# First batch loaded in four transfers and normalised by VectorE; instruction orders and PSUM banks anew

### What is the reference?

```python
xn = layernorm(x)                          # x: 4 batches x 1024 tokens x 256
# state space block, for each batch
x_inner, z = split(xn @ W_in.T)            # 512 channels each
x_conv = silu(conv4(x_inner) + conv_b)     # 4 taps along the tokens
h = scan(h -> 0.95 * h + x_conv)           # along the tokens
s_C = (x_conv @ W_x.T)[..., 16:]
y = h * (s_C @ exp(B_log).T) * silu(z)
attn = layernorm(xn + y @ W_out.T) * ln_g + ln_b
# second branch: tokens and weight rounded to a 6-bit float grid in blocks of 32
ffn = quantised(xn) @ quantised(ffn_weight).T + ffn_bias
out = x + attn + ffn
```

### Which lines change?

Batch 0 comes in by four transfers of two tiles each in place of two of four tiles. Its normalisation (eight instructions, one a tile) goes from ScalarE's `activation` to VectorE's `tensor_scalar`, with a semaphore of its own, and all that waited for it goes through `wait_xn`. The lists of calls of GpSimd, ScalarE, TensorE and VectorE are in another order for all four batches, and every bank table has other entries. Of the 56 warming transposes at the start 30 stay and 26 go to after `z_half(0, 1)`. In the diff below, of the lists only the head is shown.

```diff
@@ banks (all tables changed)
-        X_AT = [[5, 3, 0, 5], [5, 3, 3, 0], [0, 2, 0, 2], [5, 3, 5, 3]]
-        Z_AT = [[2, 0, 2, 0], [0, 3, 3, 0], [4, 5, 2, 2], [3, 5, 2, 2]]
+        X_AT = [[3, 5, 0, 3], [5, 0, 5, 0], [0, 5, 0, 2], [0, 5, 0, 5]]
+        Z_AT = [[5, 1, 3, 0], [3, 3, 5, 3], [2, 5, 2, 5], [3, 2, 0, 5]]
...
@@ SyncE
-            for g in range(2):
-                sp.dma_start(x_of(0)[:, tiles(g), :], x_tiles(0, g * HT, HT)).then_inc(in0_loaded[g], 16)
+            for i in range(4):
+                sp.dma_start(x_of(0)[:, 2 * i:2 * i + 2, :], x_tiles(0, 2 * i, 2)).then_inc(in0_loaded[i], 16)
@@ new helper
+        def wait_xn(eng, b, n):
+            if b == 0:
+                eng.wait_ge(xn0_ready, n)
+            elif b > 0:
+                eng.wait_ge(xn_ready, NT * (b - 1) + n)
@@ GpSimd, head of the list
             rstd_1(0, 0)
             rstd_1(0, 1)
             prepare_b()
+            make_bias()
             w_in_low()
             conv_tap0(0, 0)
-            dequantise(0, 0)
             conv_tap0(0, 1)
+            conv_tap0(0, 2)
             rstd_1(1, 0)
-            conv_tap0(0, 2)
-            rstd_1(1, 1)
             gate(0, 0)
-            make_bias()
             conv_tap0(0, 3)
             gate(0, 1)
+            rstd_1(1, 1)
             gate(0, 2)
+            dequantise(0, 0)
...
@@ ScalarE, head of the list
-            normalise(0, 0)
-            normalise(0, 1)
             xn_high(0, 0)
+            w_in_high()
             xn_high(0, 1)
             b_exponential()
-            w_in_high()
             mask_b()
...
@@ TensorE, head of the list
             warm(30)
-            warm(26)
             t_norm(0, 0)
             t_norm(0, 1)
             pe.wait_ge(xn_lo_ready, 1)
             x_half(0, 0)
+            x_half(0, 1)
             pe.wait_ge(xn_lo_ready, 2)
-            x_half(0, 1)
             x_half(0, 2)
             pe.wait_ge(tap1_done, 1)
             x_half(0, 3)
...
             z_half(0, 1)
             pe.wait_ge(sz_ready, 1)
+            warm(26)
+            pe.wait_ge(tap1_done, 4)
             z_half(0, 2)
...
@@ VectorE, new function
+            def normalise_first(g):
+                dve.wait_ge(nmr1_ready, g + 1)
+                for t in range(g * HT, (g + 1) * HT):
+                    dve.tensor_scalar(xn_of(0)[:, t, :], x_of(0)[:, t, :], rstd1[:, t:t + 1], nmr1[:, t:t + 1],
+                                      ALU.mult, ALU.add).then_inc(xn0_ready, 1)
@@ VectorE, head of the list
             mean_var(0, 1)
+            normalise_first(0)
             ffn_amax()
+            normalise_first(1)
             w_in_split()
+            xn_low(0, 0)
+            ffn_scale()
             block_max(0, 0)
-            ffn_scale()
-            block_scale(0, 0)
-            xn_low(0, 0)
             ffn_round()
             xn_low(0, 1)
+            block_scale(0, 0)
             ffn_error()
-            block_max(0, 1)
             ffn_step()
-            block_inverse(0, 0)
             token_stats(1, 0)
             token_stats(1, 1)
-            block_scale(0, 1)
+            conv_tap2(0, 0)
             aggregate(1, 0)
-            conv_tap2(0, 0)
             ffn_tie()
+            mean_var(1, 0)
             conv_tap1(0, 0)
+            conv_tap2(0, 1)
+            aggregate(1, 1)
+            conv_tap1(0, 1)
+            token_stats(2, 0)
+            conv_tap2(0, 2)
             ffn_tie_step()
-            aggregate(1, 1)
-            quantise(0, 0)
-            conv_tap2(0, 1)
...
```

More of the change, by code:

```diff
@@ L167, in build @@
         sinv = cbank[:, 3 * nbn:4 * nbn]
-        in0_loaded = [sem(f"in0_loaded{i}") for i in range(2)]
+        in0_loaded = [sem(f"in0_loaded{i}") for i in range(4)]
         x_loaded = sem("x_loaded")
@@ L218, in build @@
         xn_ready = sem("xn_ready")
+        xn0_ready = sem("xn0_ready")
         amax_done = sem("amax_done")
@@ L818, in _ @@
             square(1, 2)
-            silu_z(2, 2)
+            square(1, 3)
+            silu_z(2, 3)
             s_high(2)
-            silu_z(2, 3)
             xn_high(3, 0)
+            square(1, 4)
+            square(1, 5)
             normalise(3, 1)
+            xd_high(2, 0)
+            y_high(2, 0)
             xn_high(3, 1)
-            square(1, 3)
-            xd_high(2, 0)
-            moments(1, 0)
+            xd_high(2, 1)
+            y_high(2, 1)
             tap_3(3, 0)
             tap_0(3, 0)
-            y_high(2, 0)
-            square(1, 4)
-            y_high(2, 1)
+            moments(1, 0)
+            y_high(2, 2)
             tap_3(3, 1)
             tap_0(3, 1)
-            y_high(2, 2)
+            silu_z(3, 0)
+            tap_3(3, 2)
+            tap_0(3, 2)
             y_high(2, 3)
+            square(1, 6)
             silu_x(3, 0)
[L838 to L841, removed]
             square(1, 7)
-            silu_z(3, 0)
-            tap_0(3, 2)
+            moments(1, 1)
+            norm_2(1, 0)
             tap_3(3, 3)
-            moments(1, 1)
             tap_0(3, 3)
+            square(2, 0)
+            square(2, 1)
             silu_x(3, 1)
-            square(2, 0)
             silu_x(3, 2)
@@ L1036, in _ @@
             x_half(1, 0)
-            pe.wait_ge(y_ready, 2)
-            cb_product(0, 2)
+            w_ffn_transposes()
+            pe.wait_ge(y_ready, 3)
+            x_half(1, 1)
             pe.wait_ge(xd_lo_ready, 1)
             cb_product(0, 3)
-            pe.wait_ge(y_ready, 3)
-            x_half(1, 1)
+            pe.wait_ge(tap1_done, 5)
+            x_half(1, 2)
             pe.wait_ge(w_ffn_lo_ready, 1)
+            out_ffn(0, 0)
+            pe.wait_ge(tap1_done, 6)
+            x_half(1, 3)
             pe.wait_ge(y_ready, 4)
             z_half(1, 0)
-            out_ffn(0, 0)
-            pe.wait_ge(tap1_done, 5)
+            pe.wait_ge(tap1_done, 7)
             out_ffn(0, 1)
             out_ffn(0, 2)
+            out_y(0, 0)
             pe.wait_ge(sz_ready, 5)
-            t_deq(0, 1)
[L1052 to L1055, removed]
-            pe.wait_ge(xd_lo_ready, 2)
[L1057 to L1064, removed]
-            pe.wait_ge(sz_ready, 6)
-            z_half(1, 2)
+            z_half(1, 1)
+            out_y(0, 1)
+            out_y(0, 2)
+            pe.wait_ge(tap1_done, 8)
+            out_ffn(0, 3)
+            pe.wait_ge(taken, 1)
+            t_deq(0, 1)
+            out_y(0, 3)
+            pe.wait_ge(taken, 3)
+            z_half(1, 2)
+            pe.wait_ge(sz_ready, 6)
+            out_ffn(0, 4)
+            pe.wait_ge(xd_lo_ready, 2)
+            out_ffn(0, 5)
             out_y(0, 4)
-            pe.wait_ge(tap1_done, 8)
+            pe.wait_ge(taken, 4)
+            t_norm(2, 0)
+            out_y(0, 5)
+            pe.wait_ge(taken, 5)
             z_half(1, 3)
-            pe.wait_ge(taken, 4)
-            out_ffn(0, 5)
+            pe.wait_ge(sz_ready, 7)
+            out_ffn(0, 6)
             s_product(1)
-            pe.wait_ge(sz_ready, 7)
-            t_norm(2, 0)
-            pe.wait_ge(sz_ready, 8)
-            out_ffn(0, 6)
-            out_y(0, 5)
             out_y(0, 6)
@@ L1127, in _ @@
+            out_y(1, 3)
+            pe.wait_ge(tap1_done, 12)
+            z_half(2, 2)
+            pe.wait_ge(xd_lo_ready, 4)
             z_half(2, 3)
             pe.wait_ge(taken, 12)
+            s_product(2)
+            out_ffn(1, 4)
             out_ffn(1, 5)
-            pe.wait_ge(s_lo_ready, 3)
+            out_y(1, 4)
+            pe.wait_ge(sz_ready, 11)
             t_norm(3, 0)
             pe.wait_ge(sz_ready, 12)
+            out_ffn(1, 6)
+            pe.wait_ge(taken, 13)
             cb_product(2, 0)
-            pe.wait_ge(taken, 13)
+            out_y(1, 5)
@@ L1135, in _ @@
+            out_y(1, 6)
+            pe.wait_ge(s_lo_ready, 3)
+            pe.wait_ge(xn_lo_ready, 7)
+            t_deq(2, 0)
+            pe.wait_ge(taken, 14)
+            out_ffn(1, 7)
+            pe.wait_ge(y_ready, 9)
             cb_product(2, 1)
-            out_y(1, 5)
-            pe.wait_ge(y_ready, 9)
-            out_ffn(1, 6)
-            pe.wait_ge(xn_lo_ready, 7)
+            out_y(1, 7)
+            pe.wait_ge(y_ready, 10)
+            pe.wait_ge(taken, 15)
             t_norm(3, 1)
-            out_y(1, 6)
@@ L1247, in token_stats @@
                 for t in range(g * HT, (g + 1) * HT):
+                    if b == 0 and t % HT == 2:
+                        dve.wait_ge(in0_loaded[2 * g + 1], 16)
                     dve.bn_stats(bn6[:, t, :], x_of(b)[:, t, :]).then_inc(bn_done, 1)
@@ L1486, in _ @@
+            s_low(0)
+            quantise(0, 0)
+            token_stats(2, 1)
+            y_product(0, 0)
+            mean_var(2, 0)
             ffn_unscale()
+            y_product(0, 1)
             xn_low(1, 0)
+            xn_low(1, 1)
+            y_product(0, 2)
             w_out_sums()
-            s_low(0)
-            quantise(0, 1)
-            y_product(0, 0)
```

(145 more changed lines are left out.)

369 lines of the change are left out of this document (170 added, 199 removed).

### What does the profiler show before the change?

How to read it: one execution, slowest core, us unless ns; L and a number is a source line. 1 busy time by engine, 2 the same in 40 slices (tenths; PEclk the granted TensorE clock), 3 DMA queues, 4 the chain that set the end, 5 groups by cost and what they waited for, 6 DMA issues and landing times.

```text
span 223.3 us, 3592 instructions
## 1 busy us (share of the span) xinstructions
PE 201.2 (90%) x1276; PEld 168.5 (75%) x1276; DVE 198.8 (89%) x274; ACT 148.4 (66%) x243; POOL 176.7 (79%) x117
## 2 busy tenths in 40 slices
PE   7759679859999999999999999999999999986990
PEld 7648458526699888786689986896889969776990
DVE  2899999999988999798999899789988999877784
ACT  2399679767865688377979852649958754374731
POOL 1406699879999778878799959969999988489493
PEclk9999999999999999999999999999999999999997
DMA  6995100000000000003200220000000002200045
GB/s 209 275 330 167 47 0 0 1 0 3 0 0 4 0 0 0 3 1 99 89 3 1 94 97 0 0 3 0 0 0 3 1 0 97 91 5 0 22 169 188
DMA packets 10809, 11.18 MB, mean 50 GB/s; under 512 B 680, under 2 KB 10152, under 8 KB 10792
## 3 DMA queue, kind: packets, MB, share of 16 engines
q1 hardware_dynamic: 9520, 9.96, 13.7%
q10 hardware_dynamic: 1272, 0.99, 1.6%
HBM read 6.76 MB, written 4.19 MB: 49 GB/s over the span
## 4 chain that ended last, share of the span: by engine, by line
PE 61%; DVE 16%; ACT 7%; issue 6%; POOL 6%; DMA 2%; POOLq 0%; DVEq 0%; ACTq 0%
PE work L896 13%; PE work L897 12%; PE work L898 12%; PE work L987 6%; PE work L992 6%; PE work L988 5%; PE work L892 4%; ACT rows L641 3%; DVE xc L1307 3%; PE work L952 2%; DVE bn L1248 2%; DVE hy_rows L1345 2%; DVE y_lo L1349 2%; DVE xn_lo L1297 2%; POOL xc L384 2%
## 5 line engine op out<-in xcount | busy, mean ns | idle before, releaser
L896 PE MATMUL work<-xn_hi,w_in_lo 128*128 128x512 f32 x128 | 51.4, 402 | 6.3 <-DVE xc L1307 3.4
L897 PE MATMUL work<-xn_lo,w_in_hi 128*128 128x512 f32 x128 | 50.1, 391 | 0.0
L898 PE MATMUL work<-xn_hi,w_in_hi 128*128 128x512 f32 x128 | 49.9, 390 | 0.0
L1307 DVE SCALAR_TENSOR_TENSOR xc<-work,cw,xc 128x1023 f32<-128x1023 f32 (+1 forms) x32 | 40.4, 1271 | 2.4 <-ACT tap L677 2.1
L391 POOL TENSOR_TENSOR hy_rows<-hy_rows,sz 128x1024 f32<-128x1024 f32 x16 | 32.0, 1999 | 8.5 <-ACT sz L684 5.9
L1334 DVE TENSOR_TENSOR_SCAN hy_rows<-cbank,xc 128x1024 f32<-128x1024 f32 x16 | 36.3, 2276 | 0.4 <-ACT xc L688 0.4
L384 POOL TENSOR_TENSOR xc<-xc,tap 128x1021 f32<-128x1021 f32 x16 | 32.6, 2036 | 4.5 <-DVE xc L1307 4.3
L896 PEld LDWEIGHTS work<-xn_hi,w_in_lo 128*128 128x128 f32 x128 | 24.0, 188 | 15.3 <-DVE xc L1307 4.3
L987 PE MATMUL work<-w_out_lo,y_hi 128*128 128x256 f32 x128 | 32.0, 284 | 0.0
L988 PE MATMUL work<-w_out_hi,y_hi 128*128 128x256 f32 x128 | 31.4, 280 | 0.0
L670 ACT ACTIVATE xc<-work,cb,cw 128x1024 f32<-128x1024 f32 x16 | 19.3, 1206 | 13.7 <-PE work L898 13.7
(11 more groups left out here) (94 smaller groups left out, 463.6 us busy)
## 6 DMA issues: line engine op xcount, KB each, us to landing
y<-rows SPq DMA_DIRECT2D x7, 512.0 KB, 2.9
rows<-L_attn_x SPq DMA_DIRECT2D x4, 512.0 KB, 3.6
rows<-L_attn_x SPq DMA_DIRECT2D x2, 1024.0 KB, 10.4
rows<-L_attn_W_in SPq DMA_DIRECT2D x2, 512.0 KB, 9.3
rows<-L_attn_W_out SPq DMA_DIRECT2D x1, 512.0 KB, 12.2
rows<-L_ffn_weight ACTq DMA_DIRECT2D x1, 256.0 KB, 5.7
xc<-L_attn_B_log ACTq DMA_DIRECT2D x1, 256.0 KB
y<-rows SPq DMA_DIRECT2D x1, 256.0 KB, 2.3
```

What stands on the lines that cost most here:

```text
L896: pe.matmul(dst, w_lo, m_hi, start=first, stop=False)
L897: pe.matmul(dst, w_hi, m_lo, start=False, stop=False)
L898: return pe.matmul(dst, w_hi, m_hi, start=False, stop=last)
L1307: dve.scalar_tensor_tensor(xc[:, c, back:], banks(X_AT[b][c])[:, 0:SEQ - back], cw[:, c, k:k + 1], xc[:, c, back:], ALU.mult, ALU.add).the ...
```

### How fast was the old version?

| | |
|---|---|
| time, median of 3 | 227.53 us (226.86 to 228.23) |
| profiled execution | 225.39 us, of which the span is 223.3 us |
| TensorE matmul busy | 201.2 us, 90% |
| TensorE weight load busy | 168.5 us, 75% |
| VectorE busy | 198.8 us, 89% |
| GpSimd busy | 176.7 us, 79% |
| ScalarE busy | 148.4 us, 66% |
| chain that ended last | TensorE 61%, VectorE 16%, ScalarE 7%, GpSimd 6%, issue 6%, DMA 2% |
| mean granted TensorE clock | 0.993 of full speed |

### Faster or slower?

Run time went up by 2.9%.

The change made the kernel slower: 232.81 us median (231.8 to 234.92, 6 runs) against 226.81 us (226.03 to 228.23, 6 runs) for the kernel before. The ratio is 1.0291, with a 95% interval of 1.0244 to 1.0339. The profiled execution of after took 234.63 us, one of the longer ones, and that of before 225.39 us, one of the shorter ones, so their spans (232.5 and 223.3 us) lie further apart than the medians do. From the head of its page: busy time of the engines, and TensorE's granted clock in 40 slices of 5.8 us.

What follows compares the result with a forecast made beforehand. It took the stretch before 60 us, with VectorE busy and TensorE waiting, as the bound: 2 us on the chunks and 1 us at the head, less 1 to 1.5 us, some 1.7 us off 227.5 us: 225.8 us, range 222.5 to 229.3.

Steps and rivals of the forecast that it cites:

- the smaller first transfer: Load of batch 0: a smaller first transfer brings the first half forward perhaps another 0.5 us ahead of 4.45 us.
- W_in, the weight of the input projections, would be late: Load at the start: W_in is issued later by two transfers and may take back some of the gain; no size given.
- The first input projection: Start of TensorE's projections: it can start some 1 to 1.5 us earlier.
- VectorE's tiles: Normalisation of batch 0 on VectorE: an estimated 0.2 to 0.3 us a tile, against about half a microsecond on ScalarE.
- bring the first projection forward by about 1 us: Batch 0's normalisation: VectorE's faster tiles bring the first half forward by about 1 us.
- The tiles should have cost 2 us: VectorE at the start: it pays about 2 us for the tiles, while about 2 us of work moves behind its first tap.
- the first tap where it was: Convolution on VectorE: its first tap stays about at 22.64 us, as moved work offsets the tiles.
- the four chunks 2 us earlier: Behind the first tap: dequantisation leaves GpSimd's part of the chain, quantisation VectorE's; the chunks come some 2 us earlier.
- part of that to be given back: VectorE before 60 us and TensorE's middle: the moved work and 26 warming transposes take back 1 to 1.5 us.
- a way to the other side: Strongest slower case: VectorE's 2 us, late low parts, new order, perhaps lower clock; about 229.5 us. Slower overall had chance 0.20.
- no idle time after 60 us: TensorE after about 60 us: no idle time and unchanged work, so a gain must come from the stretch ahead.
- the later orders: New orders and banks of the later stages: counted as nothing.

### Why was the prediction wrong?

The prediction was 225.8 us, faster; measured was 232.8 us, 2.9% slower. The main cause of the outcome is the start, in two parts of about 3 us each: the first load cut in four, whose last piece came 4 us late, and the normalisation moved to VectorE, which made GpSimd's additions run into VectorE's weight steps. With two transfers put back into the kernel after it took 230.3 us in place of 232.8 us (3.1 us by the ratios to before, 1.4 to 4.7 by their intervals), and with ScalarE's normalisation put back as well 226.6 us (another 2.8 us, 1.4 to 4.3), level with the 226.5 us of before in that comparison. The new orders and banks did nothing to the end that can be measured (ratio 1.0028, interval 0.9994 to 1.0062).

- **The load.** The prediction gave the smaller first transfer 0.5 us and feared only that W_in, the weight of the input projections, would be late. The first tiles did come 1 us earlier (3.47 against 4.45 us). The failed step is that only the first transfer was looked at: the last two tiles came at 10.24 us (before, VectorE went on to its last four at 6.19 us without a wait), and `mean_var` of the first half stands behind their statistics in VectorE's list. The first input projection, forecast 1 to 1.5 us earlier, started at 19.43 us in place of 15.58 us.

- **What held the last piece up.** Each issue takes SyncE 0.5 us, so the fourth was issued at 2.23 us, behind ScalarE's FFN weight (1.54 us) and B_log (2.09 us); before, the second and last of batch 0's was issued at 1.2 us, ahead of both. In the kernel before ScalarE's queue moved nothing between 3 and 5 us; in the kernel after it moved 0.25 MB there. The four transfers alone, put into the kernel before, cost 3.6 us (230.5 us); the later tokens left TensorE idle there too and the clock fell to 0.50 from 15 to 20 us, so a part of the 3.6 us may be the clock's. With all other transfers held back until the fourth had landed, the last four tiles ran through from 5.72 us. The Trainium skill, page "DMA: Bandwidth & Descriptors", section "Queues, rings and completion order", says that a DMA engine takes turns packet by packet between the queues that have work for it; the rows agree, as SyncE's queue, which carries batch 0, and ScalarE's moved 0.15 and 0.16 MB from 4 to 5 us. The section "Why a DMA increments its semaphore by 16 and not by 1" of that page of the Trainium skill says that a transfer runs on up to 16 engines that finish independently, and that its semaphore counts them. Why the delay is 3 to 4 us for half a megabyte of other traffic is not settled: by 7 us SyncE's queue, on which W_in follows batch 0, had moved 1.07 MB in the kernel after, as much as batch 0 is, and the fourth transfer had not been signalled. With ScalarE's transfers issued only when the first had landed, the last two tiles still came at 8.20 us, though ScalarE's queue moved nothing before 8 us and SyncE's only 0.26 MB from 5 to 7 us. That single engines lagged would fit, but no row here shows it.

- **VectorE's tiles.** Estimated at 0.2 to 0.3 us each, measured 0.32 to 0.35 us (1.38 and 1.29 us for four): a little more. That it would bring the first projection forward by about 1 us failed: with two transfers it started at 15.93 us with VectorE's normalisation and at 15.94 us with ScalarE's. VectorE had W_in's split (1.9 us) and the rest in its list ahead of the low part of the tokens, which the projection needs. With two transfers the low part started at 14.57 us whoever normalised; the tiles only filled a wait of 3.11 us. The prediction took the wait of TensorE for the path, while VectorE's list was as long.

- **The cost that was not in the sum.** The tiles should have cost 2 us, offset by what was moved away. They were free, and still the normalisation on VectorE cost 2.8 us. It let ScalarE prepare B (the exponential of B_log) 0.8 us earlier, and with it GpSimd's two additions for B, which then started just ahead of two steps of VectorE's quantisation of the FFN weight, the FP8 copy and the exponent mask. These, with the step behind, took 3.55 us in place of 1.28 us, and the first tap of the convolution on VectorE came 2.1 us later. With GpSimd's two additions cut to one column both steps were back at 0.42 us, the tap came 1.4 us earlier, and the ratio to before fell from 1.0154 to 1.0079: 1.7 us of the 2.8 us, though by the intervals anything from 0.1 to 3.3 us. The Trainium skill, page "SBUF — State Buffer", section "Who interferes with whom", says that VectorE's copies, casts and `tensor_scalar`, when they run in a mode with two ports, use a port pair that is shared with GpSimd, and that who issues first holds it for the whole instruction; the trace agrees, with VectorE's instruction, started during GpSimd's, ending 0.3 us behind it each time.

- **The order behind the first tap.** The prediction put the first tap where it was, 22.64 us, since 2 us of work were moved behind it. With only the orders and banks new it was 23.30 us: nearly right. It expected the four chunks 2 us earlier: the low part of S (the product of x_conv with W_x), which needs all four, came at 45.2 us there in place of 47.3 us, so this was right. It also expected part of that to be given back: all of it seems to have been, as the low part of batch 1's second half ended at 54.2 us there and at 51.3 us before, and the time was the same. The mechanism was right, the term that was returned was too small.

- **The clock.** It was named only as a way to the other side. The shorter warming and the late load left TensorE idle from 7 to 14 us, and the clock was at 1.2 GHz from 9 to 22 us: a projection's matmuls were 0.43 us apart in place of 0.23 us. With two transfers and the warming back at the head the kernel took 227.9 us in place of 230.3 us (1.8 us by the ratios, 0.4 to 3.3). But the clock by itself is not the main cause: with two transfers and ScalarE's normalisation the warming was short too, the clock was 0.61 from 15 to 20 us, and the kernel was level with before. These 1.8 us, the 1.7 us of GpSimd's additions and the 2.8 us of the normalisation are not to be added up: at full clock GpSimd's first addition came 1 us earlier and missed VectorE's copy but for its end, so the repairs overlap.

- **The later stages.** The prediction took TensorE to have no idle time after 60 us, from a row that ends at 80 us. From 100 to 120 us it was idle for 0.7 us before, and with the new orders for 1.2 us from 60 to 80 us and 1.8 us from 100 to 120 us. "Nothing" for the later orders was still right in the total, as the orders alone were level with before.

- **The range.** 222.5 to 229.3 us was too narrow above: its worst case of 229.5 us took VectorE's 2 us and the clock into account, but no transfer that comes 4 us late and no VectorE step that takes three times as long beside GpSimd.

### What carries over to other kernels?

When a load is cut into pieces, look for when the last piece lands, not the first: each piece costs issue time (0.5 us here), and another engine's transfers get in between; then see what in the waiting engine's list stands behind the last piece. When work leaves an engine at the start, ask what that engine will now release earlier, and whether VectorE's copies, casts and scalar steps will then run beside GpSimd's; here a shift of 0.8 us brought the first tap 2.1 us later. Work that fills a wait is free but gains nothing if the next entry of the same list was due by then anyway.

### What did the runs show of the hardware that had not been expected?

- VectorE's one-input steps on 128x512 elements took 0.42 us alone and 0.45 to 2.50 us when they started during a GpSimd addition; they ended 0.27 to 0.30 us behind it, whatever its length. Two-input steps were touched too: the last scaling of the FFN weight took 0.66 us before and 1.28 us after, where GpSimd's dequantisation ran beside it.
- A transfer of 256 KB issued at 2.23 us needed 8.0 us until its tiles could be used in the kernel after, while the first one, issued at 0.72 us, needed 2.7 us.
- The same gap of 1.8 us in TensorE's work near 110 us was followed by a stretch at a lower clock in some executions (mean 0.66 from 110 to 115 us with two transfers alone) and by none in others (1.00 with the warming at the head). With GpSimd's additions cut short the ten runs fell into two groups: 226.7 to 226.8 us with a mean clock of 0.982 to 0.987 (two runs), and 228.4 to 229.6 us with 0.965 to 0.967 (eight). What decides between them is not shown, and such groups are a part of the spread of every difference above.
